# Spreading pair weights around the first stacks, with their high parts kept in stack slots

**Trace summary.** The page is one execution under the profiler, slowest core; times in us unless marked ns, Lnnn a source line. Parts: engine busy times, 40 slices in busy tenths (PEclk is TensorE's granted clock), DMA queues, the critical chain, the costliest instruction groups (busy, mean ns, idle before and its releaser), DMA issues.

```text
span 553.4 us, 7015 instructions
## 1 busy us (share of the span) xinstructions
PE 510.4 (92%) x2523; PEld 220.3 (40%) x2523; DVE 440.4 (80%) x413; ACT 85.6 (15%) x110; POOL 285.0 (51%) x297
## 2 busy tenths in 40 slices
PE   7989408999998989999999999999999999999997
PEld 4334104444443434444434334444434344444443
DVE  3889517778969968778889787878899888899864
ACT  4675201010020002010030012010120200000005
POOL 5787775777777777777777777773000000000000
PEclk9999758999998999999999999999999999999999
DMA  6479999736544786354554875354557852655720
GB/s 150 145 166 205 201 229 245 178 61 165 136 100 110 175 210 143 94 140 96 136 137 121 200 164 130 96 131 130 123 115 163 189 134 60 141 123 134 174 64 1
DMA packets 49296, 77.71 MB, mean 140 GB/s; under 512 B 14514, under 2 KB 22122, under 8 KB 48110
## 3 DMA queue, kind: packets, MB, share of 16 engines
q1 hardware_dynamic: 40046, 72.53, 55.0%
q0 software_dynamic: 9216, 4.74, 5.2%
HBM read 14.30 MB, written 0.01 MB: 26 GB/s over the span
## 4 chain that ended last, share of the span: by engine, by line
PE 75%; issue 3%; DVE 3%; SPq 3%; DMA 2%; ACT 1%; DVEq 0%; ACTq 0%
PE sums L556 43%; PE Y L542 28%; SPq L419 3%; DVE Q L892 2%; DMA stack<-HL 2%; PE Y L508 2%; PE sums L520 1%; PE Y L529 1%; PE Y L667 0%; ACT L804 0%; DVE EV L867 0%; SPq L428 0%; ACT HL L811 0%; ACT HL L800 0%; ACT HL L806 0%
## 5 line engine op out<-in xcount | busy, mean ns | idle before, releaser
L892 DVE SCALAR_TENSOR_TENSOR Q<-Y,pair_bias,EV 128x1024 f32<-128x1024 f32 x264 | 324.6, 1277 | 74.2 <-PE Y L542 39.2
L492 POOL DMA_INDIRECT nat<-in_emb,xs x288 | 282.9, 982 | 91.3 <-issue 87.2
L556 PE MATMUL sums<-Q,mlpW 128*64 128x512 f32 x1104 | 259.9, 603 | 0.0
L542 PE MATMUL Y<-stack,pairW 128*128 128x512 f32 x624 | 177.5, 417 | 25.1 <-issue 18.2
L542 PEld LDWEIGHTS Y<-stack,pairW 128*128 128x128 f32 x624 | 109.0, 190 | 124.7 <-issue 79.0
L556 PEld LDWEIGHTS sums<-Q,mlpW 128*64 128x64 f32 x1104 | 70.6, 137 | 140.5 <-issue 128.1
L744 ACT CAST HL<-EV 128x1024 fp32r<-128x1024 f32 x24 | 25.0, 1047 | 174.0 <-DMA stack<-HL 148.3
L842 DVE TENSOR_SCALAR HL<-Q,H 125x2048 bf16<-125x2048 f16 x48 | 34.1, 764 | 8.2 <-ACT Q L686 4.4
L618 PE MATMUL Y<-HL,mlpW 125*32 125x512 bf16 x576 | 33.9, 380 | 1.1 <-DVE HL L842 1.1
L717 ACT COPY EV<-Y 128x1024 f32<-128x1024 f32 x9 | 9.1, 1013 | 141.1 <-PE Y L508 113.4
L873 DVE TENSOR_TENSOR HL<-EV,HL 128x1024 fp32r<-128x1024 f32 x24 | 29.2, 1215 | 1.1 <-ACT HL L744 1.1
(11 more groups left out here) (63 smaller groups left out, 97.1 us busy)
## 6 DMA issues: line engine op xcount, KB each, us to landing
stack<-HL SPq DMA_DIRECT2D x368, 128.0 KB
mix<-EV SPq DMA_DIRECT2D x24, 256.0 KB
nat<-in_emb,xs POOLq DMA_INDIRECT x288
mlpW<-in_mlp_weights SPq DMA_DIRECT2D x3, 1088.0 KB, 20.2
EV<-EV SPq DMA_DIRECT2D x24, 128.0 KB, 2.6
mlpW<-in_emb SPq DMA_DIRECT2D x6, 500.0 KB
pairW<-Q SPq DMA_DIRECT2D x8, 320.0 KB, 9.7
pairW<-EV SPq DMA_DIRECT2D x8, 320.0 KB, 15.0
```

The source lines that it names most:

```text
L492: nc.gpsimd.indirect_dma_start(nat[:, nat_slot(J, n), t, r * E:(r + 1) * E], None, emb, bass.IndirectOffsetOnAxis(ap=xs[:, n * TB + t, f:f ...
L542: mm = nc.tensor.matmul(Y[slot][:, s, :], pairW[:, tile * PARTS:(tile + 1) * PARTS], stack[:, field_at(i, n)[1], s, :], start=(k == 0), st ...
L556: mm = nc.tensor.matmul(acc(n)[s * M1:(s + 1) * M1, :], mlpW[:, g, s, :], Q[:, where, s, :], start=(g == 0), stop=(g == NG - 1))
L892: nc.vector.scalar_tensor_tensor(out=Q[:, at % Q_SLOTS, :, :], in0=Y[slot][:], scalar=pair_bias[:, g:g + 1], in1=second, op0=ALU.add, op1= ...
```

**Old kernel.**

| what | before |
|---|---|
| median of three runs | 552.34 us |
| the profiled execution | 555.25 us, span 553.4 us |
| TensorE matmul busy | 510.4 us (92%) |
| VectorE busy | 440.4 us (80%) |
| GpSimd busy | 285.0 us (51%) |
| ScalarE busy | 85.6 us (15%) |
| SyncE's queue, share of 16 engines | 55.0% |

**Reference program.**

```python
e = emb[idx]                       # 2048 rows x 24 fields x 32
z = e.mean(axis=2)
A = relu(relu(z @ se_w1.T) @ se_w2.T)
v = e * A[:, :, None]
# for both t = e and t = v, all 276 pairs i < j of fields:
p = (einsum('bpe,pef->bpf', t[:, I_IDX, :], bl_W) + bl_b) * t[:, J_IDX, :]
h = bn_relu(concat_p @ w1 + b1)    # 17664 -> 64
h = bn_relu(h @ w2 + b2)           # 64 -> 32
out = sigmoid(h @ w3 + b3)
```

**Modification.** The staging area of the high parts moves from Q to the stack slots 4 to 6. Ahead of the first stacks SyncE now issues pieces 0 and 1 of the pair weights whole, the high parts of piece 2, and MLP piece 0; the rest follows after the stacks of the first four fields. High and low parts have semaphores of their own. Stacks in slots 4 to 6 wait, at first use, for the high parts of all pieces; VectorE's wait for the pieces goes. The first row transposes for the second chunk move from group 8 to 14, the second from 20 to 24.

```diff
--- before.py
+++ after.py
@@ -21,6 +21,7 @@
 EV_BLOCKS = 10
 NAT_BLOCKS = 4
 STACK_SLOTS = 7
+HIGH_AT = 4
 Q_SLOTS = 5
 Y_SLOTS = 3
 W_PIECES = 4
@@ -36,7 +37,7 @@
 SPREAD_AT = (0, 0, 2, 3)
 
 
-ROWS_AT = ((8, 20, 44), (8, 24, 46), (12, 34, 50))
+ROWS_AT = ((14, 24, 44), (8, 24, 46), (12, 34, 50))
 HIDDEN_AT = (48, 50, 54)
 HIDDEN_APART = 2
 GATES_AT = ((53, 54, 55), (55, 56, 57), (58, 59, 60))
@@ -254,7 +255,7 @@
 
         WP = NT * PARTS // W_PIECES
         w_low = EV[:, 6:9, :, :].rearrange("p j s b -> p (j s b)")[:, 0:WP]
-        w_high = Q[:].rearrange("p k s b -> p (k s b)")[:, 0:WP].bitcast(F32R)
+        w_high = stack[:, HIGH_AT:, :, :].rearrange("p k s b -> p (k s b)")[:, 0:WP]
         up_raw = EV[:, 9, :, :].rearrange("p s b -> p (s b)")[:, 0:F * E]
 
 
@@ -322,6 +323,7 @@
         ident_clear, ident_done, a_clear = sem("ident_clear"), sem("ident_done"), sem("a_clear")
         up_in, hi_up, up_ready = sem("up_in"), sem("hi_up"), sem("up_ready")
         w_in, hi_w, lo_w, pairW_in = sem("w_in"), sem("hi_w"), sem("lo_w"), [sem(f"pairW_in{c}") for c in range(W_PIECES)]
+        pairW_low_in = [sem(f"pairW_low_in{c}") for c in range(W_PIECES)]
         down_in, bias_in, vectors_in = sem("down_in"), sem("bias_in"), sem("vectors_in")
         mlpW_in = [sem(f"mlpW_in{c}") for c in range(MLP_PIECES)]
         gathered = [sem(f"gathered{k}") for k in range(NAT_BLOCKS)]
@@ -374,33 +376,39 @@
                 load_table(J)
             sp.dma_start(pair_bias[:], biases).then_inc(bias_in, 16)
 
-            def spread_weights(c):
+            def spread_high(c):
 
                 cols = slice(c * WP, (c + 1) * WP)
                 sp.wait_ge(hi_w, 1)
                 for q in (0, 1):
                     sp.dma_start(pairW[q * E:(q + 1) * E, cols].bitcast(F32),
                                  w_high[c * E:(c + 1) * E, :].bitcast(F32)).then_inc(pairW_in[c], 16)
+
+            def spread_low(c):
+
+                cols = slice(c * WP, (c + 1) * WP)
                 sp.wait_ge(lo_w, 1)
                 for q in (2, 3):
                     sp.dma_start(pairW[q * E:(q + 1) * E, cols].bitcast(F32),
-                                 w_low[c * E:(c + 1) * E, :]).then_inc(pairW_in[c], 16)
+                                 w_low[c * E:(c + 1) * E, :]).then_inc(pairW_low_in[c], 16)
 
             def load_mlp(c):
                 part = slice(mlp_groups[c].start, mlp_groups[c].stop)
                 sp.dma_start(mlpW[:, part, :, :].rearrange("p g a m -> p (g a m)"),
                              mlp_weights[:, part.start * 2 * M1:part.stop * 2 * M1]).then_inc(mlpW_in[c], 16)
 
-            for c in range(W_PIECES):
-                spread_weights(c)
             def load_mlp_late(c):
 
                 last = (mlp_groups[c].stop * 2 * M1 - 1) // TABLE
                 sp.wait_ge(hot_used, PICK * (last + 1 if last < NB else NB))
                 load_mlp(c)
 
+            spread_high(0)
+            spread_low(0)
             load_mlp_late(0)
-            load_mlp_late(1)
+            spread_high(1)
+            spread_low(1)
+            spread_high(2)
             sp.dma_start(vec1[:], vectors1).then_inc(vectors_in, 16)
             sp.dma_start(vec2[:], vectors2).then_inc(vectors_in, 16)
             sp.dma_start(w2s[:], second).then_inc(vectors_in, 16)
@@ -409,6 +417,10 @@
             def build_stack(i, n):
                 I, r = i // 4, i % 4
                 at, slot = field_at(i, n)
+                if HIGH_AT <= at < STACK_SLOTS:
+
+                    for c in range(W_PIECES):
+                        sp.wait_ge(pairW_in[c], 32)
                 if at >= STACK_SLOTS:
                     before, its_chunk = field_before(i, n)
                     sp.wait_ge(y_done, its_chunk * NG + last_of_field[before] + 1)
@@ -443,9 +455,14 @@
             for n in range(NCH):
                 for i in users[1:4]:
                     build_stack(i, n)
-                    if n == 0 and users.index(i) < 3:
-                        load_mlp_late(users.index(i) + 1)
                 swap(0, n)
+                if n == 0:
+                    spread_low(2)
+                    spread_low(3)
+                    load_mlp_late(1)
+                    spread_high(3)
+                    load_mlp_late(2)
+                    load_mlp_late(3)
                 for g in range(NG):
                     for P in range(NPAIR):
                         if g == MIX_AT[P]:
@@ -536,7 +553,8 @@
                     if g == first_of_field[i]:
                         pe.wait_ge(stack_in[field_at(i, n)[1]], stack_landed(i, n))
                     if n == 0:
-                        pe.wait_ge(pairW_in[tile * PARTS // WP], 64)
+                        pe.wait_ge(pairW_in[tile * PARTS // WP], 32)
+                        pe.wait_ge(pairW_low_in[tile * PARTS // WP], 32)
                 for s in range(2):
                     for k, (i, tile) in enumerate(parts):
                         mm = nc.tensor.matmul(Y[slot][:, s, :], pairW[:, tile * PARTS:(tile + 1) * PARTS],
@@ -706,7 +724,7 @@
                     if n == 1 and J < 4:
 
                         for c in range(W_PIECES):
-                            act.wait_ge(pairW_in[c], 64)
+                            act.wait_ge(pairW_low_in[c], 32)
                         act.wait_ge(up_ready, 2)
                     if block_before(J, n) is not None:
                         old, its_chunk = block_before(J, n)
@@ -885,9 +903,6 @@
                 at = n * NG + g
                 if at >= Q_SLOTS:
                     dve.wait_ge(q_free, at - Q_SLOTS + 1)
-                else:
-                    for c in range(W_PIECES):
-                        dve.wait_ge(pairW_in[c], 64)
                 second = mix[:] if kind == "mixed" else EV[:, ev_slot(blocks[0], n), :, :]
                 nc.vector.scalar_tensor_tensor(out=Q[:, at % Q_SLOTS, :, :], in0=Y[slot][:],
                                                scalar=pair_bias[:, g:g + 1],
```

**Estimate beforehand.** Where the change acts, the prediction took the one queue of block transfers as the bound. It summed 13 + 1.5 - 3 to about 11.5 us gained and predicted 541 us, from 535 to 547.

**Effect.** Change in run time: +0.7%.

After the change the median is 554.71 us against 553.56 us before (twenty runs each). The ratio, after over before, is put at 1.007 with a 95% interval of 1.0046 to 1.0093, although the two medians differ by only 0.2%; why it is the larger is not known. The ratio leaves out one run of after that took 828.79 us at a mean granted clock of 0.56. The predicted 541 us and the whole range were missed: there is no gain, and in this comparison a small loss.

The account below looks back on a forecast made before the run.

Parts of the forecast that it names:

- The bytes in front of the first stack are worth 13 us: Ahead of the first field's stack: 3.0 MB fewer queued, 11 to 16 us of transfer; first product about 13 us earlier.
- The first matmuls give back 1.5 us of reduced clock: First eight product matmuls, 3.77 us at a reduced clock: the shorter interval without products gives back some 1.5 us.
- The transfers are drained at about the same end, and the stall is 3 us: Moved bytes behind the first stack: drained at some 107 us before, about the same end expected; 3 us taken off.
- Field 5's stack waits for the high parts and stands behind the last MLP pieces: At the mixed group, now at about 102: its field 5 waits for every high part, behind the last MLP pieces.
- From 100 us TensorE is full, so a gain at the start is kept: From 100 us on: TensorE is busy 10.00 of 10 us, so a gain at the start is kept.
- the prediction's strongest way to the other side: Before group 22: repeated TensorE stalls on stacks of fields 4, 5 and MLP pieces return all 14 us; 554 us; slower 0.03.
- GpSimd's gathers of rows as a second limit: Gathers end at 379 whatever TensorE does, last user runs at 396: nothing waits there up to some 15 us earlier.

Follow-up runs that it names:

- the second comparison: Changed kernel and the kernel before run again without edit, for second traces: 555.94 us (median of ten) against 553.79 us (thirteen runs), ratio 1.0029.

**Why the prediction was wrong.**

The main cause of the outcome: the change gained 10.7 us at the start of the products and gave back 8.4 us of it in one stall some 30 us later; two smaller losses, 3.5 us together, ate the rest and 1.25 us more. The stall stood ahead of the first mixed group, which takes fields 1 and 5 and so waits for the stack of field 5.

The prediction's sum was 13 us gained at the first product, 1.5 us regained from the clock, and 3 us lost to a stall: 11.5 us. The step that failed is the 3 us, with the expectation behind it that the transfers would be drained at about the same end: the stall cost 8.4 us. Measured against the sum, 2.3 us are missing at the first product, 1.5 us at the clock and 5.4 us at the stall, and 3.5 us were lost at two places that the sum doesn't have. These make the 12.7 us between a gain of 11.5 us and a loss of 1.25 us.

The ledger, from the traces of both kernels (two each) and of two variants of the changed one, in us. The variants are the changed kernel with all high parts of the pair weights issued ahead of the first stacks, and the changed kernel with MLP pieces 2 and 3 issued behind the stacks of fields 5 and 4. The marks are the first matmuls of the gates (the factors A of the first chunk, from which v is made), the first product, the row transposes ahead of group 44, and the end of the span. The first and the third mark, in the first traces of before and of the changed kernel:

```profile
63.77 2.90 PE L529 MATMUL Y<-a_stack,gate_up 128*128 128x512 f32 x6 [4.88 <-DVE a_stack L861]
152.53 1.03 PE L508 MATMUL Y<-ident,nat 128*128 128x128 f32 x8
...
65.52 2.90 PE L546 MATMUL Y<-a_stack,gate_up 128*128 128x512 f32 x6 [4.90 <-DVE a_stack L879]
149.81 1.03 PE L525 MATMUL Y<-ident,nat 128*128 128x128 f32 x8
```

| stretch | before, two traces | changed, two traces | all high parts in front | MLP pieces 2, 3 behind |
|---|---|---|---|---|
| start to the gates' matmuls | 63.77, 64.77 | 65.52, 66.32 | 65.81 | 69.51 |
| to the first product | 21.14, 17.07 | 8.37, 8.43 | 8.48 | 8.72 |
| to the transposes ahead of group 44 | 67.62, 67.61 | 75.92, 76.17 | 68.13 | 68.24 |
| to the end | 400.87, 399.05 | 400.39, 403.28 | 401.58 | 402.33 |
| span | 553.4, 548.5 | 550.2, 554.2 | 544.0 | 548.8 |

Means, changed less before: +1.65, -10.71, +8.43 and +1.88, together +1.25 us; the medians differ by 1.15 us (554.71 and 553.56), and by 2.15 us in the second comparison (555.94 and 553.79). The move of the row transposes from group 8 to 14 and from 20 to 24, which is part of the change, lies within the third stretch; both variants keep it, and their third stretch is 68.1 and 68.2 us against 67.6 us before, so it costs 0.6 us there at most.

- **"The bytes in front of the first stack are worth 13 us": the mechanism was right, the size was taken from an unlucky trace.** In the pair of traces first compared, the time from the gates to the first product fell by 12.8 us (21.14 to 8.37). That this agrees with the predicted 13 us is luck: a second trace of before has 17.07 us, and the mean gain is 10.7 us. The profiled execution of before took 555.25 us while its median stood at 552.34 us, which was a sign that its wait might be longer than usual.
- **"The first matmuls give back 1.5 us of reduced clock": wrong.** Ten of the first products still took 4.86 us in the changed kernel, 0.49 us each, as eight took 3.77 us (0.47 each) before; once the clock is up, eight take 2.13 us (0.27 each). TensorE had still been idle for 5.47 us ahead of them, and the mean granted clock from 70 to 80 us was 0.58. The Trainium skill, page "TensorE: Matmul & The Clock Gate", section "Part 1: The HAM clock gate", has two levels of that clock, 1.2 and 2.4 GHz, with the lower one after idleness; the trace agrees: the idle gap is followed by matmuls at nearly twice the time.
- **"The transfers are drained at about the same end, and the stall is 3 us": this is the step that failed.** In the changed kernel, taking 3.0 MB from the front emptied the queue before the first stack was ready: from 60 to 70 us the DMA share fell from 1.02 to 0.23, about 8 us of transfer time unused (0.79 of 10 us). The same bytes had to go later, and from 110 to 120 us the share was 0.94 instead of 0.27. So the end of the transfers moved back while the products moved forward. That alone did not make the stall, though: in the two variants the share from 110 to 120 us is as high (0.94 and 1.01), and TensorE loses 0.4 us at most ahead of the mixed group. What counts is what stands ahead of the stack of field 5.
- **"Field 5's stack waits for the high parts and stands behind the last MLP pieces": the right wait, at too small a price.** The high parts were staged in the slots that this stack needs. SyncE's program stood still until the last of them had landed at 100.07 us, 11.89 us after its issue, since it stood in the queue behind low parts and an MLP piece. The stack was issued at 100.22 and landed at about 111.3 us, behind two more MLP pieces and the transfers that fill the mixed group's second operand. TensorE idled 5.96 us (6.71 in the second trace). The clock after it was 0.50, which added 1.2 us on the next six products and 0.7 us (0.2 in the second trace) on the contraction behind them: about 8 of the 8.4 us. Where the rest goes is not shown. The Trainium skill, page "DMA: Bandwidth & Descriptors", section "Queues, rings and completion order", says that on each DMA engine descriptors are consumed in the order of their ring; the traces agree: with two MLP pieces put behind the stack instead of ahead of it, it was used 7 us after its issue and nothing waited.
- **Shown by experiment.** With the last high parts moved ahead of the first stacks the changed kernel took 545.01 us (0.9863 of before, 95% interval 0.9779 to 0.9946), the stretch that holds the stall fell from 76.0 to 68.1 us, and the gain at the start stayed. With MLP pieces 2 and 3 behind the stacks instead it took 546.78 us (0.987, 0.9801 to 0.9939), and the stretch 68.2 us. These are four runs each, and both intervals lie below 1. Either half of the cause, taken away, removes the stall but for 0.4 us at most; so neither the late issue nor the queued bytes alone explain it.
- **"From 100 us TensorE is full, so a gain at the start is kept": too simple.** Before, TensorE was full because its inputs had landed some 10 us before they were needed (an estimate: by the DMA share of 0.66 from 100 to 110 us the transfers were drained at about 107 us, and the mixed group came behind 116.86). That slack was about as long as the gain, and moving the products forward spent it.
- **"Ending at 554 us", the prediction's strongest way to the other side:** the time came within 1 us of it, and the prediction had given "slower" a chance of 0.03 and "within 1%" 0.07. But that scenario had repeated stalls, on the stacks of fields 4 and 5 and on MLP pieces. The traces have one, on the stack of field 5; from 60 to 140 us TensorE never waited for an MLP piece. That the time agrees is partly luck, since 3.5 us of the loss lie elsewhere.
- **GpSimd's gathers of rows as a second limit:** they ended at 381 us and their last user ran at 393 us in the changed kernel. In the variant with all high parts in front the last transposes began at 386.28 us, still without a wait.
- **Still open:** the two smaller losses, 1.65 us in the picking of rows before the gates and 1.88 us in the part behind group 44. The first shows as 1.3 to 2.2 us in which TensorE stood still among the row-picking matmuls, with nothing in the profile that it waited for, in all four traces with the changed order and in neither of before; no run looks into why. The second goes with stretches of half clock around 160 to 200 us, where TensorE waits on VectorE; their length differs between two traces of the same kernel (mean granted clock from 155 to 200 us: 0.96 and 1.00 before, 0.96 and 0.92 changed), so two traces can't tell whether the change lengthens them.

**What to carry to other kernels.**

When transfers are reordered in a queue that is full up to the point of need, the bytes don't go away: draw the landing time of every later item against its new, earlier time of need, and look for a stretch where the queue now runs empty, since what is not moved there is moved later (here the share rose from 0.27 to 0.94 some 50 us later). Whether that costs time depends on which transfer stands behind those bytes. A buffer lent to staging makes its first real user wait for the slowest transfer out of it, and that wait should be emptied before, not after, the bulk that nobody needs yet; moving one 640 KB pair of transfers turned 1.003 of the time before into 0.986, in one comparison. And a wait read from one profiled execution that is slower than the median may be longer than usual (here 21.14 us, and 17.07 us in a second trace).

**What the runs showed of the hardware that was not expected.**

In the changed kernel 6.0 and 6.7 us of idle TensorE cost 8.4 us (mean of two traces): six product matmuls took 2.90 us behind the gap instead of 1.66, and the contraction behind them 3.50 us (2.99 in the second trace) instead of 2.79, at a granted clock of 0.50 from 111.6 to 114.5 us. SyncE also needed about 0.7 us for each part of a stack that it issued, although much of the DMA engines stood free: 16 parts of the first four stacks took it 10.91 us from 69.08 us on, and the engines' share was 0.35 from 69 to 71 us and 0.76 from 70 to 80 us. So the order within the program sets times too, and not the bytes alone.
